# GpSimd's scatters of expert outputs wait for the next step's sums on TensorE

### Which function is being tuned?

```python
x = x + attn(layernorm(x), ...)
xt = layernorm(x).reshape(-1, 256)
gates = sigmoid(xt @ expert_sel.T)                      # 8192 x 32
sel_val, sel_idx = top_k(gates, 4)
gate_full = zeros.at[n, sel_idx].set(sel_val)
scores = relu(einsum('nd,edf->nef', xt, keys)) * gate_full[:, :, None]
x = x + einsum('nef,efv->nv', scores, values)
```

### Which lines change?

GpSimd's step gets a second wait: on `y_done`, which TensorE raises by one when the output sums of a step are written, up to the count of the next step. Since no step follows the last one, TensorE raises the count by two there. The wait on `ycopy_ready` and `dest_ready` stays ahead of it. `settled_on` is the function that both waits call; in the loop, where the count is computed, it writes the count to a register and waits on `plan_ready` too.

```diff
--- before.py
+++ after.py
@@ -1315,7 +1315,7 @@
                         pe.matmul(cols, h_hi[:, q, c], v_hi, start=True, stop=False)
                         pe.matmul(cols, h_hi[:, q, c], v_lo, start=False, stop=False)
                         mm = pe.matmul(cols, h_lo[:, q, c], v_hi, start=False, stop=True)
-                    mm.then_inc(y_done, 1)
+                    mm.then_inc(y_done, 2 if isinstance(i, int) and i == NSTEPS + Y_LAG - 1 else 1)
 
             loop(pe, step, drain=Y_LAG)
 
@@ -1392,6 +1392,7 @@
         def _(pool):
             def step(i, r, ring):
                 settled_on(pool, ycopy_ready, i + 1, dest_ready)
+                settled_on(pool, y_done, i + 2)
                 for s in range(SUB):
                     pool.indirect_dma_start(
                         expert_rows, bass.IndirectOffsetOnAxis(ap=dest[:, r, s:s + 1], axis=0), y[:, r, s, :],
```

### What did one profiled run look like?

One profiled execution on the slowest core, in us unless ns is written; L12 is line 12 of the kernel. 1 busy time (PEld: TensorE's weight loads), 2 busy tenths in 40 slices (PEclk: granted clock), 3 DMA queues, 4 the chain that ended last, 5 costly groups with the idle time before them and its releaser, 6 DMA issues. The chain is left out here.

```text
span 1411.0 us, 30680 instructions
## 1 busy us (share of the span) xinstructions
PE 1136.4 (81%) x8007; PEld 1038.2 (74%) x8008; DVE 1014.4 (72%) x2344; ACT 795.6 (56%) x1489; POOL 836.6 (59%) x903
## 2 busy tenths in 40 slices
PE   6699999999999989999999740699999999991000
PEld 6588888788878877887898540699999999991000
DVE  3878787878878787878787357366666666660999
ACT  3467556855675575568555532377777777770000
POOL 1523666776767677667766657177777777773000
PEclk9799999999999999999999865699999999996555
DMA  6000111221212122111211726366666666658998
GB/s 212 1 16 31 61 59 64 69 76 45 83 67 71 42 75 72 55 68 67 75 61 54 287 78 200 112 199 203 195 197 198 191 201 190 201 162 270 412 412 334
DMA packets 119840, 192.81 MB, mean 137 GB/s; under 512 B 17378, under 2 KB 93420, under 8 KB 118384
## 3 DMA queue, kind: packets, MB, share of 16 engines
q1 hardware_dynamic: 82672, 114.03, 25.1%
q0 software_dynamic: 26112, 67.68, 13.1%
q10 hardware_dynamic: 11008, 10.52, 2.2%
HBM read 101.09 MB, written 95.26 MB: 139 GB/s over the span
## 5 line engine op out<-in xcount | busy, mean ns | idle before, releaser
L1396 POOL DMA_INDIRECT expert_rows<-y,dest x288 | 286.6, 995 | 115.1 <-issue 84.1
L1134 POOL DMA_INDIRECT lists<-rows,slot x256 | 298.1, 1164 | 74.4 <-issue 70.9
L1301 PE MATMUL ps<-xt_hi,keys 128*128 128x128 f32 x1152 | 225.1, 282 | 0.0
L1301 PEld LDWEIGHTS ps<-xt_hi,keys 128*128 128x128 f32 x1152 | 189.8, 195 | 0.1
L1372 DVE TENSOR_TENSOR xt_lo<-ps,xt_hi 128x512 fp32r<-128x512 f32 x144 | 99.6, 692 | 110.8 <-ACT xt_hi L1329 109.9
L1301 PE MATMUL ps<-xt_lo,keys 128*128 128x128 f32 x576 | 160.1, 278 | 0.0
L866 DVE TENSOR_TENSOR k_lo<-ksq,k_hi 128x512 fp32r<-128x512 f32 x128 | 100.8, 815 | 79.1 <-ACT k_hi L659 79.1
L542 PE MATMUL ps<-wv_hi,k_hi 128*128 128x256 f32 x512 | 146.0, 285 | 0.0
L544 PE MATMUL ps<-wv_lo,k_hi 128*128 128x256 f32 x512 | 144.8, 283 | 0.0
L546 PE MATMUL ps<-wv_hi,k_lo 128*128 128x256 f32 x512 | 144.8, 283 | 0.0
L393 PE MATMUL ps<-xn2t_hi,wk_hi 128*128 128x512 f32 x256 | 105.7, 413 | 26.9 <-ACT kr L650 25.5
(11 more groups left out here) (201 smaller groups left out, 3413.5 us busy)
## 6 DMA issues: line engine op xcount, KB each, us to landing
xr<-lists SPq DMA_DIRECT2D x288, 130.0 KB
ye<-expert_rows SPq DMA_DIRECT2D x32, 1024.0 KB, 21.0
x_sb<-in_x SPq DMA_DIRECT2D x16, 512.0 KB, 3.8
residual<-xp SPq DMA_DIRECT2D x16, 512.0 KB, 4.6
experts_raw<-in_expert_in SPq DMA_DIRECT2D x8, 1024.0 KB, 17.0
resid<-residual SPq DMA_DIRECT2D x4, 2048.0 KB, 16.4
out_dram<-resid ACTq DMA_DIRECT2D x32, 256.0 KB, 8.5
expert_rows<-y,dest POOLq DMA_INDIRECT x288
```

What stands on the lines that cost most here:

```text
L1134: pool.indirect_dma_start(lists, bass.IndirectOffsetOnAxis(ap=slot[:, q, n:n + 1], axis=0), rows[:, q, n // TOPK, :], None).then_inc(scatt ...
L1301: mm = pe.matmul(ps[:, H + q % HBANKS, c], keys[:, q, s, half, k * DE:(k + 1) * DE], m[:, q, k, c], start=n == 0, stop=n == 3 * KD - 1)
L1396: pool.indirect_dma_start(expert_rows, bass.IndirectOffsetOnAxis(ap=dest[:, r, s:s + 1], axis=0), y[:, r, s, :], None, bounds_check=OUT_RO ...
```

### How long did it take before?

| | |
|---|---|
| Time, median of 3 runs | 1413.56 us (1411.03 to 1414.59) |
| Profiled execution: time, span | 1412.88 us, 1411.0 us |
| PE (TensorE) busy | 1136.4 us (81%) |
| DVE (VectorE) busy | 1014.4 us (72%) |
| POOL (GpSimd) busy | 836.6 us (59%) |
| ACT (ScalarE) busy | 795.6 us (56%) |
| L1396, the scatter of `y`, x288 | 286.6 us busy, 995 ns each; idle before 115.1 us, of it 84.1 "issue" |

### What did the forecast say?

The prediction took GpSimd's back-to-back scatters to set the expert stage's end. The change removes nothing, and the start's shift adds 2.0 us: 1413.6 + 2.0, about 1415.5 us, between 1412 and 1419 us.

### Faster or slower?

Run time stayed within half a per cent, up by 0.18%.

The changed kernel takes 1416.00 us (median of 41 runs, 1413.84 to 1418.57), the kernel before 1413.21 us (median of 41 runs, 1411.03 to 1417.65). The ratio is 1.0018, with a 95% interval of 1.0013 to 1.0023: about 2.5 us slower (the medians differ by 2.8 us). The profiled execution of the changed kernel has a span of 1414.1 us, where that of before had 1411.0.

The account below looks back on a forecast made before the run.

Parts of the forecast that it names:

- GpSimd's unbroken run of scatters sets the end: Expert stage: GpSimd, saturated from 911.93 us to its last scatter at 1283.31 us, sets the stage's end; 2.58 us a step.
- Every later wait is already met: GpSimd's steps after the start: it trails TensorE by more than a step, so the new wait there costs nothing.
- The first pair moves by 2.8 us and the second by 2.0: Stage start: first scatter pair moves from 908.51 to about 911.3 us, the second from 911.93 to 913.9 us.
- The added instructions hide behind the running scatter: GpSimd's register write and two waits per step cost nothing; otherwise 0.05 us in each of 144 steps, 7 us (slower: 0.15).
- The predicted 2.0 us: Scatter shift left after the 1.13 us gap is absorbed at the stage's start, added whole to the kernel's time.

### Why the size was right and the path was wrong

**The outcome and its main cause.** The change made the kernel about 2.5 us slower (ratio 1.0018, 1.0013 to 1.0023). The end of the kernel is set by TensorE's last output sums, which release 8 MB of loads of the residual; from their issue the DMA engines are full to the end, 134.6 us in both kernels. In the profile of the changed kernel those loads were issued 3.13 us later: 0.57 us that were there before the change could act, and 2.56 us because TensorE needed 371.89 us instead of 369.33 from its first output copy to that point. Of these, 1.82 us were lost in the first 54 of 144 steps. The held scatters move against TensorE's steps there. TensorE loads two expert numbers into registers in each step, and while GpSimd issues a scatter the matmul behind this load often comes later, mostly by up to 0.2 us. With the load of numbers taken out, 54 steps took 135.77 us without the change and 135.98 us with it; with the load they took 139.85 and 141.67 us. For the first twelve steps (0.13 us lost instead of 0.86) the kernels agree: those that hold the first pair lost 0.86 to 1.17 us there, those that don't at most 0.05. For the steps after them it rests on one profile of each kernel and is not shown. Another 0.51 us were lost in the last step, where TensorE's granted clock fell from 1.00 to 0.50 while the sums ran; in the kernel before it fell after them.

**"GpSimd's unbroken run of scatters sets the end": wrong.** This was the step that failed. The scatters are nearly all back to back at 1.29 us (one pause in the middle of the stage, 2.18 us from start to start, could take up part of a shift), and the loads of the combine stage are issued after the last of them, but the chain was followed along one branch only: the row with the issue of the residual loads at 1276.42 us was left out. With the wait for two steps ahead the last scatter came 5.18 us later than before and the kernel took 1414.14 us against 1412.90 us, ratio 1.0005 (0.9996 to 1.0014). In the kernel before, the combine loads are issued 114.2 us before the end of the span, and 110 us are enough, as three other kernels show: the last scatter has about 4 us to spare. Where TensorE is made quicker, by taking out its load of numbers, the residual loads are done early, the scatters do set the end, and the same change costs 2.7 us (1405.54 to 1408.24 us): the predicted path is real, but another one is longer in this kernel.

**"Every later wait is already met": wrong for the kernel before, right for the changed one.** The prediction said that GpSimd trails TensorE by more than a step after the start. In the kernel before, scatter pairs 6 to 54 start 0.15 to 0.9 us before the next step's copy, pairs 60 to 138 start 0.6 to 1.2 us behind it. With the wait put in from the ninth step on only, GpSimd idled 1.57 us for TensorE's sums at 931.18 us, and the kernel took 1.0013 times the time of before (1.0001 to 1.0024). In the changed kernel the first hold moves all pairs to 0.73 us or more behind the next step's copy, and no later wait held a scatter in its trace.

**"The first pair moves by 2.8 us and the second by 2.0": right.** Held in its first step alone, the first pair moved from 908.51 to 911.38 us and the second from 911.93 to 914.04 us. That kernel took 1414.65 us against 1412.90 us, ratio 1.0015 (1.0006 to 1.0024), within the intervals the same as the full change. But it got there through TensorE: from the first copy of `y` to the thirteenth it needed 32.48 us instead of 31.57 (32.43 with the full change).

**"The added instructions hide behind the running scatter": right.** The same register write and waits in every step, for a count already reached, gave 1413.36 us against 1412.90 us, ratio 0.9992 (0.9983 to 1.0001).

**Why the size came out.** The predicted 2.0 us were a shift of the scatters. The profile of the changed kernel splits its 3.1 us of span otherwise: 0.57 us before the first copy of `y`, 0.86 us in TensorE's first twelve steps, 0.96 us in the next 42, 0.22 us in the 88 after them, 0.51 us in the last one, and nothing after the issue of the residual loads. That the predicted and the measured size agree is luck.

**How the twelve steps lose 0.9 us.** In the kernel before, the first stretches from key matmul to value matmul in a step end while no scatter is under way or late in one, and 0.24 us are lost over 1.37 us each in eleven of them. With the first step held alone most of them end 0.35 to 0.6 us into a scatter, and 0.85 us are lost; 0.69 us with the full change and 1.17 us with a wait for two steps ahead. Without the load of numbers none of 280 stretches is over 1.38 us. From the kernel before to the changed one the stretch thus gives 0.45 of the 0.86 us. Another 0.36 us lie in the part of the step behind it, from the first value matmul to the next transposes: 8.77 us over these eleven steps before, 9.13 us changed, and 8.47 and 8.46 us in the two kernels without the load.

**What stays open.** The losses after the first twelve steps come from one trace each. From the 13th to the 55th copy the kernel with a wait already met and the one held from the ninth step on needed 0.7 us more than before, too, though nothing was held in the first of them and it was not slower; the kernel with the first step held alone lost nothing there. So most of the 0.96 us that the changed kernel lost there may come from the added instructions in the loop and where they leave the scatters, or from what one execution differs from the next. With the wait for two steps ahead TensorE lost 1.17 us in its first twelve steps and had won it back by the end (369.11 us to the issue of the residual loads, 369.33 before): a loss at the start need not last, and nothing here shows why it lasts in the changed kernel. Whether the clock falls before the last sums in most executions of the changed kernel isn't known either. The edit that took out the load of numbers also gave the value matmuls a fixed address; that the load and not the address is what takes longer was not tried apart, and the time lost behind the first value matmul speaks for looking at both. Beyond step 54 the pair without the load shows nothing on this, since GpSimd, through the ring of eight steps, holds TensorE back there: 2.04 us more with the change (358.81 and 360.85 us to the issue of the residual loads).

The Trainium skill, GPSIMD Engine Reference, Specifications, says that GpSimd shares its way into SBUF with VectorE, and names VectorE's instructions as the ones that collide. The traces agree: VectorE's copy of the keys takes 0.42 us or up to 0.71 us, over 0.5 us in 41 of 144 steps before and 40 after, and all 259 such copies in the eight traces begin 0.5 to 0.8 us after the start of a scatter.

The Trainium skill, Perfetto Trace Analysis, DMA Instruction — SWDGE (GPSIMD), says that the end which the profiler gives such a DMA is the end of writing its descriptors, not of moving its data. The traces agree: the last scatter ends at 1284.30 us in the kernel before, and the combine loads, which wait for it to land, are issued at 1296.79 us.

### What carries over to other kernels?

When a stage ends with several releases, follow each of them to the end of the kernel: here a load of 8 MB that TensorE released filled the DMA engines so long that the last scatter, 7 us behind, did not matter. A wait that only delays a side engine can still cost the main one, if the two now meet at a point where they disturb each other; compare the main engine's pace in the first steps with and without it. A ring between the two is a second way: once it is full, the side engine sets the pace, and a comparison of whole stages no longer tells what the main engine loses by itself; compare the part before it fills. And read a distance between two engines at several points of a stage before calling a wait met.

### What did the runs show of the hardware?

- With a load of two numbers from SBUF into TensorE's registers before it, the next matmul often comes later while GpSimd issues an indirect DMA: the stretch that ends in it is 1.42 us in the mean (815 stretches, 1.77 us at most), and 1.38 us where it would end in the pause between two of them (25). With the loads gone, and the addresses fixed, it is never over 1.38 us (280), and the kernel before became 0.65% faster (1405.54 us; ratio 0.9935, 0.9921 to 0.9949).
- From the end of the last scatter by the profile to the issue of the loads that wait for all scatters to land, 12.5 to 12.7 us pass, whether the residual loads still fill the DMA engines (12.49 us, before) or are already done (12.57 us, without the load of numbers).
- TensorE's granted clock can fall inside the last sums of a stage: their matmuls then took 0.41 us instead of 0.28, and the stage 0.51 us more.
- GpSimd's scatters and TensorE's steps keep a fixed distance for tens of steps, and it changes by about one scatter (1.3 us) at a time: from a copy of `y` to its scatter pair 2.2 us, then 3.7 us in the kernel before, and 3.6 us, then 4.9 us in the changed one. Both engines average 2.58 to 2.62 us a step in the long stretches of both kernels, though GpSimd alone needs 2.58 us and TensorE without the load of numbers needed 2.50 us (steps 12 to 54).
- A wait whose count is already reached costs GpSimd nothing when the instruction in front of it takes 0.99 us: start to start 1.29 us with and without it.
